# Two of 25 columns picked by matrix products in layer 0, and one column in every fourth attention group fetched by ScalarE

## The chip, the cores and the metric

The program runs on one core of one Trainium2 chip. The metric is the device time of one execution in microseconds; the time before is the median of three runs. A row of the trace names an engine: PE is TensorE, DVE is VectorE, ACT is ScalarE, POOL is GpSimd, SP is SyncE.

## The reference, cut to what matters

12500 nodes with 64 features, 400000 edges sorted by destination. Three message passings over all edges follow one another, with a normalisation of the nodes between them:

```
h = relu(layernorm(x))
msg = relu(h[src] + edge_attr @ Wl + bl)                # layer 0, 64 columns for each edge
x = x + (h + segment_sum(msg, dst)) @ Wn + bn
h = relu(layernorm(x))
# twice (attention layers): t = h @ W.T, 4 heads of 16 columns, and two scores for each node
alpha = leaky_relu(a_src[src] + a_dst[dst] + a_edge)
out = segment_sum(softmax_over_dst(alpha) * t[src], dst) + b   # then a batch norm
```

The costly part is to bring the row of the source node (`h[src]`, `t[src]`) to each of the 400000 edges: 64 numbers of 4 bytes in layer 0, 72 in the attention layers.

## The kernel before, in words

**Tiling.** Partition p holds the edges p*3125 to p*3125+3124. They are worked through in 125 groups of G = 25 columns, so a group is 128 x 25 edges. Loops run over quads of four groups (q = 0 to 3), 31 quads, and group 124 by itself at the end. Four buffers `rows_g[q]` take the gathered rows.

**Layer 0 (`message_edges`, L662).** GpSimd gathers one column of a group by one indirect DMA (L819), 25 for a group, 24 where q is 0: there SyncE fetches the 25th column by 128 small DMAs of one row each, 32 in each of four groups (`fetch_rows`, L277). GpSimd starts group g when group g-4 has been projected. TensorE projects a group in two parts of 13 and 12 columns: one product for each column with the edge's attributes (L856), and on top of it a product with the identity that adds the gathered rows (L864). There is one PSUM area `proj` for this, so each part waits until ScalarE has taken the part before it out by a Relu into `terms` (L899). VectorE then runs the segmented sum over a group (`scan`, L999), ScalarE copies it out in the order of the edges (L903) and stores it (L905), and lays out the flags of the next group (`keeps`, L895), which needs the scan to be over, since there is one `keeps`. Engines take their instructions in the order of the program.

**Counting.** In the first 60 groups of layer 0 the edges of each node are counted besides: VectorE makes two one-hot tiles for two groups of edges in each group (`make_hot`, L1007 and L1009, two slots), and TensorE multiplies them (25 products each, L873). After 15 quads `between` does the last five, turns the counts into places by a trip through HBM, and works out which edges the attention layers pick.

**The attention layers (`attention_edges`, L1349).** GpSimd gathers 22 columns of a group (L1476), 21 where q is 0, where SyncE fetches the 22nd. TensorE picks the other three (`pick`, L1489): the node table lies in SBUF as three bf16 pieces, 98 node columns in 14 runs of 7, and 42 products of 476 columns with a one-hot matrix (14 runs by 3 pieces) bring for each edge the seven rows of its run. VectorE masks the right one out of seven (L1572) and adds up (L1574); it makes the one-hot for the next group (L1566) out of the run numbers that TensorE spreads (L1486) from a `lane` tile (L1562). Scores (L1590 to L1614), exponentials on ScalarE (L1525, L1526), a product (L1618) and a scan (L1621) follow; ScalarE copies and stores the rows (L1531 to L1535).

**Nodes.** Between the layers the last edge's sums of each node are gathered (L1290, L1695), projected and normalised. `x_nodes` and `h_nodes` stay in SBUF from the setup through layer 0.

Of the kernel before, what the change touches and what calls it, by code (L numbers as in the profile page):

```python
# [8 lines left out]
D = 64  # L9
# [17 lines left out]
QHALF = QUADS // 2  # L27
# [41 lines left out]
PIECE_PARTS = slices((28, 28, 28, 14))  # L69

# [38 lines left out]
class Memory:  # L109


    def __init__(self, nc, ctx, ins):
# [11 lines left out]

        self.row_idx_in = ctx.enter_context(nc.semaphore("row_idx_in"))

        self.gathered = [ctx.enter_context(nc.semaphore(f"gathered{q}")) for q in range(AHEAD)]

# [56 lines left out]
        self.pick_run = sb("pick_run", [P, GROUPS, PICKS])  # L185
# [9 lines left out]
        self.row_idx = sb("row_idx", [1, P], I32)  # L195
        self.psum = ctx.enter_context(nc.psum_tensor("psum", [P, 4096], F32))

    def pieces(self, J):
# [6 lines left out]
        return v[:, J.start * n:J.stop * n].rearrange("p (j s c) -> p j s c", s=PIECES, c=ACC)  # L205

# [45 lines left out]
def alone(q):  # L252

    return q == 0


def tiles_of(q, last, whole):

    return whole if last or not alone(q) else whole - 1
# [12 lines left out]
def tiles_earlier(q, layer):  # L272

    return tiles_in(q, G) + layer * tiles_in(q, FEW)
# [387 lines left out]
def message_edges(nc, m, ctx, unordered):  # L662
# [36 lines left out]
    ranges_in = sem("ranges_in")  # L699
    fix_in = sem("fix_in")  # L700
# [14 lines left out]
    pick_src = m.area(at + 500, GROUPS, PICKS, dt=I32)  # L715
    pick_place = m.area(at + 500 + GROUPS * PICKS, GROUPS, PICKS)
    SPLIT = ((0, 13), (13, G))
    proj = m.psum[:, 0:13 * D]
    terms = m.psum[:, 1024:1024 + D * W].rearrange("p (c g) -> p c g", c=D)
    BANK = 8  # L720

    READY = 8
    lanes = m.psum[:, 3072:3072 + LO]
# [17 lines left out]
    ps_ends = m.psum[0:ACC, 1024:1024 + 2 * P].rearrange("p (a b) -> p a b", a=2)  # L741
    ps_ext = m.psum[0:D, 1536:1536 + 2 * PROJ].rearrange("p (a b) -> p a b", a=2)
    ps_c = m.psum[:, 2048:2048 + 2 * H].rearrange("p (a b) -> p a b", a=2)
    ps_w = m.psum[:, 2048 + 2 * H:2048 + 2 * H + 1]

    with nc.Block() as blk:

        @blk.sync
        def _(sp):
# [3 lines left out]
            def load_row_idx(g):  # L753
                sp.dma_start(m.row_idx[:, :], row_v[bass.ds(g * G + G - 1, 1), :], allow_slow_non_contiguous=True).then_inc(m.row_idx_in, 16)
# [5 lines left out]
            sp.dma_start(ew_all, m.edge_w.rearrange("(p f) -> p f", p=P)).then_inc(ew_in, 16)  # L760

            def stream(edge_attr):
# [3 lines left out]
                def more_idx(q, i):  # L766
                    sp.wait_ge(gathered[q], 16 * tiles_before(q, i, False, G))
                    sp.sem_inc(m.turn, 1)
                    load_idx(q, 4 * i + q + AHEAD)
# [1159 lines left out]
```

## Time and profile before

| | |
|---|---|
| median of 3 runs | 11637.88 us (11636.06 to 11639.77) |
| profiled execution, its time | 11660.12 us |
| its span | 11658.3 us |
| mean granted TensorE clock | 0.824 |
| busy: PE / DVE / ACT / POOL | 8873.5 / 6949.6 / 2552.1 / 8617.9 us |
| HBM traffic | 825 MB by DMA, mean 71 GB/s |

The span runs from the first to the last instruction; the execution's time is 1.8 us more. A busy PE counts its pipelined ends, and two kinds of POOL time stand apart: busy, and "issue", a gap of 0.3 us before each gather in which nothing that the profile shows is waited for. A granted clock of 1.00 is 2.4 GHz, 0.50 is 1.2 GHz; a number between is a mix over the stretch.

### The profile page before, as it was taken

The numbers are of one execution on the slowest core, as the hardware profiler recorded it, in microseconds if no ns is written. First come the engines' busy times: TensorE is split into PE (matmuls) and PEld (weight loads), VectorE is DVE, ScalarE is ACT, GpSimd is POOL, SyncE is SP. The second block draws the span as 40 slices with busy tenths as digits, with TensorE's granted clock in tenths as the row PEclk, the third lists the DMA queues.
The fourth block names the chain that finished last, engine by engine and source line by source line (L and its number), as shares of the span: only waits on it lengthen the run. The fifth ranks groups of instructions, "written<-read, shape, count | busy, mean of one in ns | idle before, by whom it ended". The sixth has DMA issues, their size and how long they took to land. (4 is left out here: it accounts for less than half of the span.)

```text
span 11658.3 us, 161734 instructions
## 1 busy us (share of the span) xinstructions
PE 8873.5 (76%) x44423; PEld 4949.6 (42%) x44423; DVE 6949.6 (60%) x7451; ACT 2552.1 (22%) x2473; POOL 8617.9 (74%) x9040
## 2 busy tenths in 40 slices
PE   3555555444544459999999999936999999999992
PEld 2444444333333334444444444413444444444441
DVE  5554545111111138887777777744888777777774
ACT  1222222222222112222222222211222222222220
POOL 6777777777777667777777777766777777777775
PEclk8666666555555569999999999966999999999996
DMA  5333333333333212222222222221222222222222
GB/s 140 81 81 78 83 78 81 81 79 82 78 83 78 54 39 68 68 68 68 68 68 65 68 68 67 66 52 36 71 68 68 68 65 68 68 65 68 68 67 64
DMA packets 544660, 825.34 MB, mean 71 GB/s; under 512 B 338537, under 2 KB 343244, under 8 KB 535114
## 3 DMA queue, kind: packets, MB, share of 16 engines
q0 software_dynamic: 288992, 313.48, 14.9%
q10 hardware_dynamic: 75996, 339.97, 7.6%
q1 hardware_dynamic: 179118, 167.17, 6.4%
q14 instruction: 533, 4.37, 0.1%
q8 instruction: 21, 0.34, 0.0%
HBM read 462.89 MB, written 361.81 MB: 71 GB/s over the span
## 5 line engine op out<-in xcount | busy, mean ns | idle before, releaser
L1476 POOL DMA_INDIRECT stream<-att_table,idx x4092 | 3874.4, 947 | 1248.4 <-issue 1248.4
L819 POOL DMA_INDIRECT work<-relu_table,idx x3094 | 2933.6, 948 | 952.4 <-issue 943.5
L864 PE MATMUL psum<-work,ident 128*128 128x512 f32 x1000 | 743.7, 899 | 1681.8 <-DMA work<-relu_table,idx 1378.5
L999 DVE TENSOR_TENSOR_SCAN work<-work,psum 128x1664 f32<-128x1664 f32 x125 | 452.6, 3621 | 2606.2 <-ACT psum L899 2606.2
L1476 POOL DMA_INDIRECT work<-att_table,idx x1346 | 1275.2, 947 | 453.4 <-issue 409.9
L1494 PE MATMUL psum<-h_nodes,dst_hi 128*128 128x476 bf16 x6000 | 1269.9, 366 | 186.7 <-DVE dst_hi L1566 186.4
L1494 PE MATMUL psum<-h_nodes,dst_lo 128*128 128x476 bf16 x6000 | 1259.5, 364 | 0.0
L1494 PE MATMUL psum<-h_nodes,one_hot 128*128 128x476 bf16 x6000 | 1258.5, 364 | 0.0
L856 PE MATMUL psum<-w_edge,stream 65*128 65x64 f32 x6250 | 1072.4, 349 | 179.2 <-ACT psum L899 179.2
L856 PEld LDWEIGHTS psum<-w_edge,stream 65*128 65x128 f32 x6250 | 1033.1, 261 | 340.8 <-ACT psum L899 339.1
L864 PEld LDWEIGHTS psum<-work,ident 128*128 128x128 f32 x1000 | 295.0, 325 | 1957.0 <-DMA work<-relu_table,idx 1273.0
L1621 DVE TENSOR_TENSOR_SCAN work<-work,psum 128x1768 f32<-128x1768 f32 x250 | 959.2, 3837 | 22.8
L1494 PE MATMUL psum<-one_hot,dst_lo 128*128 128x476 bf16 x4500 | 954.6, 364 | 0.0
L1494 PE MATMUL psum<-one_hot 128*128 128x476 bf16 x4500 | 954.1, 364 | 0.0
L1494 PE MATMUL psum<-one_hot,dst_hi 128*128 128x476 bf16 x4500 | 953.9, 364 | 0.0
L1494 PEld LDWEIGHTS psum<-h_nodes,dst_hi 128*128 128x128 bf16 x6000 | 567.8, 96 | 868.8 <-DVE dst_hi L1566 250.0
L1532 ACT ACTIVATE work<-work 128x1700 f32<-128x1700 f32 x250 | 864.0, 3456 | 0.0
L1494 PEld LDWEIGHTS psum<-h_nodes,one_hot 128*128 128x128 bf16 x6000 | 575.6, 96 | 642.7
L1494 PEld LDWEIGHTS psum<-h_nodes,dst_lo 128*128 128x128 bf16 x6000 | 577.1, 96 | 592.9
L1525 ACT ACTIVATE psum<-work 128x100 f32<-128x100 f32 x250 | 64.5, 258 | 3479.5 <-DVE work L1614 3479.5
L1618 DVE TENSOR_TENSOR psum<-stream,psum 128x1700 f32<-128x1700 f32 x186 | 602.8, 3241 | 352.0 <-ACT work L1526 352.0
L899 ACT ACTIVATE psum<-psum 128x832 f32<-128x832 f32 x250 | 205.4, 821 | 2484.4 <-PE psum L864 2484.4
(270 smaller groups left out, 9911.2 us busy)
## 6 DMA issues: line engine op xcount, KB each, us to landing
edge_rows<-work ACTq DMA_DIRECT2D x250, 900.0 KB
work<-att_table SPq DMA_DIRECT2D x7936, 0.3 KB
stream<-in_edge_attr SPq DMA_DIRECT2D x125, 800.0 KB
edge_sums<-work ACTq DMA_DIRECT2D x125, 800.0 KB, 3.5
stream<-att_table,idx POOLq DMA_INDIRECT x4092
work<-relu_table SPq DMA_DIRECT2D x3968, 0.2 KB
work<-relu_table,idx POOLq DMA_INDIRECT x3094
work<-att_table,idx POOLq DMA_INDIRECT x1346
```

Source lines behind the costliest of these rows:

```text
L819: pool.indirect_dma_start(rows_g[q][:, t, :], None, m.relu_table, bass.IndirectOffsetOnAxis(m.idx[:, q, t:t + 1], 0)).then_inc(gathered[q] ...
L856: nc.tensor.matmul(proj[:, (t - lo) * D:(t - lo + 1) * D], attr[k][:, t, :], m.w_edge[:, :], start=(t - lo) % BANK == 0, stop=False)
L864: last_one = nc.tensor.matmul(proj[:, (t - lo) * D:(end - lo) * D], m.ident[:, :], rows_g[q][:, t:end, :].rearrange("p g c -> p (g c)"), s ...
L899: nc.scalar.activation(terms[:, :, 1 + lo:1 + hi], proj[:, 0:(hi - lo) * D].rearrange("p (g c) -> p c g", c=D), ACT.Relu).then_inc(relued, 1)
L999: nc.vector.tensor_tensor_scan(sums[k].rearrange("p c g -> p (c g)"), keeps.rearrange("p c g -> p (c g)"), terms.rearrange("p c g -> p (c ...
L1476: pool.indirect_dma_start(rows_g[q][:, t, :], None, m.att_table, bass.IndirectOffsetOnAxis(m.idx[:, q, t:t + 1], 0)).then_inc(gathered[q], 16)
L1494: done = nc.tensor.matmul(ps_rows[c], hots[c][:, b, :], pieces[:, :, piece, :], start=b == 0 and piece == 0, stop=b == RUNS - 1 and piece ...
L1525: nc.scalar.activation(weights[:, :, 1:W], args[:, 1, :, 1:W], ACT.Exp)
L1532: nc.scalar.activation(rows_out[k][:, :, 0:ACC], sums[k][:, :, 1:W].rearrange("p c g -> p g c"), ACT.Copy).then_inc(rows_ready, 1)
L1618: nc.vector.tensor_tensor(by_head(terms)[:, :, :, 1:W], by_head(rows_g[q][:, :, 0:ACC].rearrange("p g c -> p c g")), along(weights[:, :, 1 ...
L1621: nc.vector.tensor_tensor_scan(flat(sums[k]), flat(factors), flat(terms), 0.0, ALU.mult, ALU.add).then_inc(scanned, 1)
```

## The change

In layer 0 GpSimd gathers 23 columns of a group instead of 25 (22 where q is 0, SyncE's column is now number 22). TensorE picks the last two, as in the attention layers: a copy of `h_nodes`, split into three bf16 pieces at the start by ScalarE and VectorE in eight parts, lies over `h_nodes` and `x_nodes` themselves (both are loaded again from HBM before the node stage of layer 0). A pick has 42 products of 448 columns, into one PSUM area for both. The projection goes in four parts of 7, 6, 6 and 6 columns, with the picks of the next group laid between them. Counting goes at 2, 1, 2, 1 one-hots a group over 80 groups instead of two over 60. In the attention layers, where q is 2, ScalarE fetches the 22nd column by 128 one-row DMAs, in pieces of 16, 20, 16, 12, 24, 16 and 24 rows laid behind its other work. The numbers of runs and masks of all picks are worked out at the start rather than in `between`. Semaphores that the layers share are counted on.

```diff
+COUNTS = (2, 1, 2, 1)
+QHALF = (GROUPS - 1) // sum(COUNTS)
+PICKS_0 = 2
+FEW_0 = G - PICKS_0
...
 def tiles_of(q, last, whole):
-    return whole if last or not alone(q) else whole - 1
+    return whole if last or not (alone(q) or whole == FEW and by_act(q)) else whole - 1
...
+    SPLIT = ((0, 7), (7, 13), (13, 19), (19, G))
+    SPLITS = len(SPLIT)
+    proj = m.psum[:, 0:7 * D]
+    ps_rows = m.psum[:, 512:512 + RUN * D].rearrange("p (r c) -> p r c", r=RUN)
...
 # gpsimd
-                pool.wait_ge(projected, 2 * (4 * i + q) + 2)
+                pool.wait_ge(projected, SPLITS * (4 * i + q + 1))
...
 # tensor
+            def pick(g, c, first=0, end=RUNS):
+                if first == 0:
+                    pe.wait_ge(m.hot_ready, PICKS_0 * g + c + 1)
+                    pe.wait_ge(taken, PICKS_0 * g + c + 1)
+                for b in range(first, end):
+                    pieces = m.relu_pieces(slice(b * RUN, (b + 1) * RUN))
+                    for piece in range(PIECES):
+                        done = nc.tensor.matmul(ps_rows, hots[c][:, b, :], pieces[:, :, piece, :], ...)
+                if end == RUNS:
+                    done.then_inc(m.picked, 1)
...
+            def project_part(q, g, i, part, last):
+                k = q % 2
+                lo, hi = SPLIT[part]
+                if part == 0:
+                    pe.wait_ge(attr_in[k], 16 * (2 * i + q // 2 + 1))
+                pe.wait_ge(relued, SPLITS * g + part + 1)
+                for t in range(lo, hi):
+                    nc.tensor.matmul(proj[...], attr[k][:, t, :], m.w_edge[:, :], ...)
+                if part == 0:
+                    pe.wait_ge(gathered[q], 16 * tiles_before(q, i, last, FEW_0))
+                if part == SPLITS - 1:
+                    pe.wait_ge(combined, PICKS_0 * (g + 1))
+                    ...
+                nc.tensor.matmul(proj[...], m.ident[:, :], rows_g[q][:, lo:hi, :], ...).then_inc(projected, 1)
...
             def project(q, g, i, last=False):
+                project_part(q, g, i, 0, last)
+                if not last:
+                    pick(g + 1, 0, 0, RUNS // 2)
+                project_part(q, g, i, 1, last)
+                if not last:
+                    pick(g + 1, 0, RUNS // 2, RUNS)
+                project_part(q, g, i, 2, last)
+                if not last:
+                    spread_lane(g + 2)
+                    pick(g + 1, 1)
+                project_part(q, g, i, 3, last)
...
             def first(q, g, i):
                 project(q, g, i)
-                for slot in range(2):
-                    count_up(slot, 2 * g + slot + 1)
+                pe.wait_ge(hot, sum(COUNTS) * i + sum(COUNTS[0:q + 1]))
+                for n in range(COUNTS[q]):
+                    ...
+                    count_up(nth % 2, sum(COUNTS) * i + nth + 1)
...
 # scalar, before the loop
+            for b, J in enumerate(RELU_PARTS):
+                rest = rests[b % 2][:, 0:width(J), :]
+                if b > 1:
+                    act.wait_ge(m.split, b - 1)
+                nc.scalar.activation(rest, m.h_nodes[:, J, :], ACT.Copy).then_inc(rest_ready, 1)
+                act.wait_ge(rest_ready, b + 1)
+                nc.scalar.activation(m.relu_pieces(J)[:, :, 0, :], rest, ACT.Copy).then_inc(m.first_piece, 1)
+                act.wait_ge(m.first_rest, b + 1)
+                nc.scalar.activation(m.relu_pieces(J)[:, :, 1, :], rest, ACT.Copy).then_inc(m.second_piece, 1)
...
 # vector
+            def take_picked(q, g, c):
+                dve.wait_ge(m.picked, PICKS_0 * g + c + 1)
+                ...
+                nc.vector.tensor_tensor(chosen, ps_rows, along(mask, 2, D), ALU.mult).then_inc(taken, 1)
+                dve.drain()
+                nc.vector.tensor_reduce(rows_g[q][:, FEW_0 + c, :], ...).then_inc(combined, 1)
+                dve.drain()
...
+            def next_picks(q, g):
+                for c in range(PICKS_0):
+                    take_picked((q + 1) % AHEAD, g + 1, c)
+                    make_pick_hot(g + 2, c)
+                lane_of(g + 3)
...
             def first(q, g, i):
-                for slot in range(2):
-                    make_hot(slot, 2 * g + slot, 2 * g + slot + 1)
+                next_picks(q, g)
+                for n in range(COUNTS[q]):
+                    nth = sum(COUNTS[0:q]) + n
+                    make_hot(nth % 2, sum(COUNTS) * i + nth, ...)
                 scan(q, g, i)
+            def second(q, g, i, last=False):
+                if not last:
+                    next_picks(q, g)
+                scan(q, g, i)
...
 # message_nodes, sync
+            sp.dma_start(m.h_nodes[:, :, :], m.relu_table.rearrange("(p j) c -> p j c", p=NP)).then_inc(h_in, 16)
+            for p, cols, rows in x_rows:
+                sp.dma_start(m.x_nodes[p, cols, :], rows).then_inc(x_in, 16)
...
 # attention_edges, scalar
+            def fetch(lo, hi):
+                _, nodes = nc.values_load_multi_w_load_instructions(m.act_idx[0:1, lo:hi], ...)
+                for e, node in enumerate(nodes):
+                    act.dma_start(rows_g[2][lo + e:lo + e + 1, FEW - 1, :], m.att_table[bass.ds(node, 1), :]).then_inc(act_rows_in, 16)
...
                 if not last:
                     lay_out(1 - k, g + 1, n + k)
+                if not last and (q < 2 or ahead and q == 3):
+                    fetch(*((64, 80), (100, 116), None, (24, 40))[q])
...
                 act.dma_start(out_v[:, bass.ds(g * G, G), :], rows_out[k]).then_inc(stored[k], 16)
+                if q == 2 and ahead:
+                    wait_act_idx(i + 1)
+                if q < 2 or ahead:
+                    fetch(*((80, 100), (116, 128), (0, 24), (40, 64))[q])
```

## Rows read from the trace of the kernel before

**Rows 1.** Page, part 5: line, engine, operation, count, busy us, mean ns, idle before.

```profile
L1476 POOL DMA_INDIRECT stream<-att_table,idx x4092 | 3874.4, 947 | 1248.4 <-issue 1248.4
L819 POOL DMA_INDIRECT work<-relu_table,idx x3094 | 2933.6, 948 | 952.4 <-issue 943.5
```

**Rows 2.** Waits, whole span: waiting instruction, its releaser, us in total, times, longest.

```profile
PE psum L864 <- DMA work<-relu_table,idx: 1378.5, 100, 17.7
DVE work L1604 <- DMA stream<-att_table,idx: 365.2, 129, 3.6
```

**Rows 3.** Windows: stretch, length, busy us (count) by engine, granted clock, DMA share, GB/s.

```profile
1000.00:2000.00 1000.00, 537.83 (x3535) 426.73 (x3533) 525.50 (x213) 204.67 (x128) 756.01 (x800) 0.63 0.33 79
3000.00:3500.00 500.00, 246.21 (x928) 184.04 (x928) 62.42 (x32) 103.86 (x65) 377.98 (x401) 0.53 0.34 81
6000.00:7000.00 1000.00, 968.97 (x4849) 469.22 (x4848) 785.55 (x961) 239.54 (x265) 756.40 (x799) 1.00 0.28 67
```

**Rows 4.** Timeline near 1000 us, layer 0 with counting: start us, us, engine, line.

```profile
1000.82 0.85 ACT L899 ACTIVATE psum<-psum 128x832 f32<-128x832 f32 x1 [11.89 <-PE psum L864]
1001.72 2.89 PE L856 MATMUL psum<-w_edge,stream 65*128 65x64 f32 x24 [0.94 <-ACT psum L899]
...
1004.45 2.38 PE L864 MATMUL psum<-work,ident 128*128 128x512 f32 x4
...
1007.69 3.62 DVE L999 TENSOR_TENSOR_SCAN work<-work,psum 128x1664 f32<-128x1664 f32 x1 [11.88 <-ACT psum L899]
...
1011.35 3.25 ACT L903 ACTIVATE work<-work 128x1600 f32<-128x1600 f32 x1 [3.69 <-DVE work L999]
...
1011.64 2.71 DVE L1007 TENSOR_TENSOR one_hot<-dst_hi,psum 128x2450 bf16<-128x2450 f32 x1
...
1015.23 1.54 ACT L895 ACTIVATE work<-keep 128x1600 f32 x1 [0.63 <-ACT work L903]
...
1017.66 2.70 DVE L1007 TENSOR_TENSOR one_hot<-dst_hi,psum 128x2450 bf16<-128x2450 f32 x1
```

**Rows 5.** Timeline near 6000 us, attention layer.

```profile
6000.47 14.21 SPq L284 DMA_DIRECT2D work<-att_table  x32
...
6005.17 0.65 DVE L1572 TENSOR_TENSOR work<-psum,pick_mask 128x476 f32<-128x476 f32 x1
...
6006.98 2.03 DVE L1566 TENSOR_TENSOR dst_lo<-psum,run_of 128x1792 bf16<-128x1792 f32 x1
...
6012.67 0.54 DVE L1562 COPY chunk_tmp<-pick_run 128x384 f32 x1
...
6014.51 5.04 PE L1494 MATMUL psum<-h_nodes,dst_lo 128*128 128x476 bf16 x24
6019.39 3.82 PE L1494 MATMUL psum<-one_hot,dst_lo 128*128 128x476 bf16 x18
```

**Rows 6.** Timeline in `between` and near 3015 us.

```profile
1947.94 2.90 PE L873 MATMUL psum<-one_hot 128*98 128x128 bf16 x25 [8.14 <-DVE one_hot L1009]
...
1979.58 1.55 ACT L895 ACTIVATE work<-keep 128x1600 f32 x1 [34.81 <-issue]
...
3014.73 5.38 PE L856 MATMUL psum<-w_edge,stream 65*128 65x64 f32 x24 [0.94 <-ACT psum L899]
```

**Rows 7.** Window from just before the end of a run of products.

```profile
4331.00:4337.00 6.00, 0.38 (x2) 0.00 (x0) 0.00 (x0) 0.00 (x0) 4.55 (x5) 0.95 0.17 32
```

**Rows 8.** Timeline of the start, and the last scan of layer 0.

```profile
6.36 0.65 ACTq L391 DMA_DIRECT2D heads<-in_L_gnn_as  x1
...
61.10 21.50 ACTq L919 DMA_DIRECT2D edge_sums<-blank  x1
...
3954.43 3.62 DVE L999 TENSOR_TENSOR_SCAN work<-work,psum 128x1664 f32<-128x1664 f32 x1 [28.61 <-ACT psum L899]
```

**Rows 9.** Lines by form: the split of the table for the attention layers.

```profile
L1188 ACT ACTIVATE psum<-work 128x1792 f32<-128x1792 f32 x6 | 10.0, 1667 | 26.8 <-DMA h_aside<-h_nodes 14.5 <-DVE h_nodes L1201 8.8 <-DVEq L1216 3.5
L1199 DVE TENSOR_TENSOR psum<-psum,h_nodes 128x1904 f32<-128x1904 f32 x4 | 8.6, 2150 | 26.2 <-ACT h_nodes L1190 26.2
```

More of the change, by code:

```diff
@@ new lines, in spread_lane @@
+            def spread_lane(g):
+                pe.wait_ge(m.lane_ready, g + 1)
+                for c in range(PICKS_0):
+                    done = nc.tensor.matmul(ps_lane[:, c, :], lane[:, c, :], m.ident[:, :], start=True, stop=True)
+                done.then_inc(m.spread, 1)
+            def pick(g, c, first=0, end=RUNS):
[5 more added lines that the diff above has]
+                    for piece in range(PIECES):
+                        done = nc.tensor.matmul(ps_rows, hots[c][:, b, :], pieces[:, :, piece, :],
+                                                start=b == 0 and piece == 0, stop=b == RUNS - 1 and piece == PIECES - 1)
+                if end == RUNS:
+                    done.then_inc(m.picked, 1)
@@ L886, in between @@
                 nc.tensor.matmul(ps_before, m.before[0:HI, 0:HI], run_count[:, LO - 1:LO], start=True, stop=True).then_inc(before_ready, 1)
+            pe.wait_ge(m.split, len(RELU_PARTS))
+            spread_lane(0)
+            pick(0, 0)
+            spread_lane(1)
+            pick(0, 1)
             run_halves(pe, first, between, project)
@@ L896, in body @@
                 act.wait_ge(terms_free, g + 1)
-                for half, (lo, hi) in enumerate(SPLIT):
-                    act.wait_ge(projected, READY + 2 * g + half + 1)
+                for part, (lo, hi) in enumerate(SPLIT):
+                    act.wait_ge(projected, READY + SPLITS * g + part + 1)
                     nc.scalar.activation(terms[:, :, 1 + lo:1 + hi],
@@ new lines, in _, with lane_of, make_pick_hot @@
+            dve.drain()
+            def lane_of(g):
+                numbers = m.pick_run[:, bass.ds(g, 1), FEW_0 - FEW:PICKS].rearrange("p g c -> p (g c)")
+                nc.vector.tensor_copy(lane, along(numbers, 2, P)).then_inc(m.lane_ready, 1)
+            def make_pick_hot(g, c):
+                dve.wait_ge(m.spread, g + 1)
+                nc.vector.tensor_tensor(hots[c], along(ps_lane[:, c, :], 1, RUNS), along(m.run_of[:, :], 2, P),
+                                        ALU.is_equal).then_inc(m.hot_ready, 1)
@@ L1060, in between @@
                 nc.vector.tensor_copy(m.last_row[:, :], found)
-            run_halves(dve, first, between, scan)
+            run_halves(dve, first, between, second)
             dve.wait_ge(fix_in, 16)
@@ L1369, in attention_edges @@
     stored = [sem(f"stored{k}") for k in range(2)]
[L1370 to L1373 removed]
+    lanes_0 = GROUPS + 2 + layer * GROUPS
+    spreads_0 = GROUPS + 1 + layer * GROUPS
+    hots_0 = PICKS_0 * (GROUPS + 1) + layer * PICKS * GROUPS
+    picks_0 = PICKS_0 * GROUPS + layer * PICKS * GROUPS
     W = G + 1
@@ L1601, in body @@
                     dve.wait_ge(rows_in, 16 * P * (i + 1))
+                if by_act(q) and not last:
+                    dve.wait_ge(act_rows_in, 16 * P * (i + 1))
                 by_edge = rows_g[q][:, 0:FEW, ACC:ROW].rearrange("p g h -> p h g")
```

241 lines of the change are left out of this document (155 added, 86 removed).

## The prediction

> **What bounds the kernel now.** I read the costliest groups of the page first. POOL's gathers stand at the top, and the gap before each is "issue", not a wait: in layer 0 (2933.6 + 952.4) / 3094 = 1.256 us a gather, in the attention layers (3874.4 + 1248.4) / 4092 = 1.252 us [rows 1]. A mean group of layer 0 has 24.75 gathers, so 31.1 us; one of the attention layers 21.75, so 27.2 us. The waits say who is late: TensorE's identity product waits 1378.5 us for gathers in layer 0, VectorE's first score 365.2 us in the attention layers [rows 2]. The windows give the room elsewhere: around 1000 us PE is busy 54% at clock 0.63, around 3000 us 49% at 0.53, and in the attention layers 97% at 1.00 [rows 3]. So POOL ends last in all three, with much room in layer 0 and hardly any in the attention layers.
>
> **What is removed.** Layer 0 loses 250 gathers, 250 x 1.256 = 314 us of POOL; the attention layers lose 31 each, 62 x 1.252 = 78 us. POOL's own pace in layer 0 becomes 22.75 x 1.256 = 28.6 us a group. If POOL still ended last everywhere, the gain would be 392 us. The question is what the rest needs for a group.
>
> **What is added in layer 0, as sums.** A pick has 42 products of 448 columns. In the attention layers 24 of 476 columns take 6019.39 - 6014.51 = 4.88 us, 0.203 each [rows 5]; by columns 0.191, so 8.04 us a pick, 16.1 us for two. At full clock twelve columns of the projection take 1004.45 - 1001.72 = 2.73 us, 0.23 each, 5.7 for 25 [rows 4]. The identity product of a part of 384 columns I put at 0.9 us, between 0.7 and 1.2: the pair of rows 4, 512 and 256 columns, takes 2.38 at a mixed clock, 1.2 for 384. With 0.45 for the spread, PE has 26 us of work a group, 29 with counting. That is beside 28.6 and looks balanced. Sums don't decide here, though, since the order of instructions ties the engines into a ring.
>
> **The ring.** Start at the end of pick (g+1, 1) on PE, t = 0, warm clock, no counting:
> - VectorE masks, adds up and makes the next one-hot: from 6005.17 to 6006.98 + 2.03 it is 3.84 us [rows 5]; the lane tile, a copy of 256 elements, I put at 0.4 (0.2 to 0.6). Only then does `scan(g)` come in its program: 3.62 us [rows 4]. t = 7.9.
> - ScalarE must see that scan: copy out 3.25, store, `keeps` 1.54. From the scan's end (1011.31) to the end of `keeps` (1016.77) it is 5.46 us [rows 4]. The first Relu of group g+1 has 448 columns where one of 832 takes 0.85 [rows 4]; I put 0.5. t = 13.9.
> - PE can't begin part 1 of group g+1 before this Relu, having one `proj`. It has done part 3, part 0 and half a pick by 9.5 and stands for 4.5 us. Then part 1 (6 x 0.23 + 0.9 = 2.25), the other half of the pick 4.02, part 2 2.25, spread 0.45, pick (g+2, 1) 8.04: 17.0 us. t = 30.9, and the ring is closed.
>
> So T(0) = 31.0 us with small latencies, over POOL's 28.6 and level with the 31.1 of now: the 45 groups without counting gain nothing.
>
> **Counting lies in the ring.** In `first`, the one-hots stand between `next_picks` and `scan`; before, they stood ahead of the scan too, but nothing of the group waited for a pick, and VectorE had them made in the 16 us in which everybody waited for gathers. One costs 1017.66 - 1011.64 = 6.02 us [rows 4]. By ScalarE's way T(1) = 37.0 and T(2) = 43.0. PE has a second way: it waits for the group's one-hots before part 0 of the next. At n = 1 they are ready at 10.2, counting takes 2.9 at the lower clock [rows 6], part 0 some 3.3 (2.6 warm, 4.9 cold: twelve columns take 5.38 there against 2.89) [rows 4, 6], half a pick 4.2: 20.6 against ScalarE's 19.9. T(1) = 38.3 with a little cold in the rest. At n = 2: 16.2, counting 4.7, part 0 2.9, half a pick 4.2, 28.0 against 25.9: T(2) = 45.5. They alternate 2, 1, 2, 1, mean 41.9, between 40.0 (warm, ScalarE's way) and 45.5 (cold up to the second half of the pick).
>
> **The clock.** After PE's last product at 4331.4 the granted clock is 0.95 over 4331 to 4337, so it fell to 1.2 GHz some 5 us after [rows 7]. In the groups that count PE stands 8 and 14 us and will start cold; that is in the numbers above. [...] If it falls, the first 3 to 4 us after the gap run at half pace, 1.7 to 2 us, and I take 1.5 for all: T(0) = 32.5, between 31.0 and 35.5. The Trainium skill ("TensorE: Matmul & The Clock Gate", "HAM oscillation") says that long waits between bursts of products put the clock back and every burst then starts slow. By that rule every group would pay, 0.5 us more than I take, 20 us in the sum; the trace agrees that idle time drops the clock (0.95 over that stretch), and no row shows a gap of 4.5 us in dense work.
>
> **Once-only parts.** ScalarE is held by the issue at L919 until 82.6 [rows 8]. Then comes the split: for 14 columns three copies of 896 elements (1667 ns for 1792 [rows 9], so 0.9) and one subtraction between them (1.1, as VectorE's one-hot of 1792 takes 2.03 [rows 5]), 4.0 us, 28 for all; 6 us of masks; a first one-hot, two picks partly cold (10 and 8) and the first group: pick (1, 1) ends near 165 (150 to 180). POOL has four groups ahead, so this is in the ring's account alone. `between` keeps ScalarE's `keeps` waiting 34.81 us where it usually is 0.63 [rows 4, 6]; it was largely hidden by the gathers and now is not: 38 with the cold part 0 after it (33 to 45). The last group has no picks: three Relu waits and a scan, 27. Loading x and h again moves 6.4 MB beside 24 gathers (24 x 1.25 = 30 us [rows 1]) for which the first addition waits. At the 79 GB/s of rows 3 it would take 81 us and be 50 late; the queues moved that little because little was asked, so I take 4, between 0 and 50.
>
> **The sum for layer 0.** 165 + 80 x 41.9 + 38 + 43 x 32.5 + 27 = 4980 us to the end of the last scan. Now it is 3954.43 + 3.62 = 3958 [rows 8]. So +1022.
>
> **The attention layers.** POOL goes from 27.2 to 26.9 us a group (21.5 gathers). PE needs 126 x 0.203 = 25.6 and 0.7 for the spread, 26.3, so it still fits. ScalarE gets 32 row fetches a group. On SP 32 take 14.21 us, 0.44 each [rows 5]; with two loads of the numbers (an estimate of 1.5 each from the gaps around SP's) and its 7 to 8 us of work ScalarE comes to 25. In the worst place (24 rows after the store where q is 3) the next exponentials are up to 1 us late, and VectorE has 365.2 / 129 = 2.8 us in the groups in which it waits [rows 2]. Gain 78, less 4: -74. As other end I take the 0.65 us that ScalarE's own small DMA issues cost at the start [rows 8]; it stands among the rivals. Program length and table loads I put at nothing, POOL's pace covering them.
>
> The profiled execution took 11660.1 us, 22 above the median. 11660.1 + 1022 - 74 + 4 (reloading x) = 12612 for a profiled one, 12590 beside the median.
>
> **Rivals.**
> - *A, POOL still ends last.* The ring isn't one, since engines reach far enough ahead: then sums decide, PE's 26 to 29 against POOL's 28.6, and the time is 11638 - 392 + 20 = 11270. For it: the sums fit closely, and VectorE (4 + 4 + 9 us a group) has half its time free. Against: `scan(g)` stands behind the take of pick (g+1, 1) in one program, and rows 4 show `keeps` starting 3.9 us after the scan that freed it, behind a copy on the same engine. It decides where T is under 28.6; the time breaks even at a mean T of (3958 + 74 - 165 - 38 - 27) / 123 = 30.9. The Trainium skill ("PSUM — Partial Sum Buffer") states that the queues of ScalarE, VectorE and GpSimd are strict FIFO, which is the rule against this rival and against the change; were it not so, the 11270 would stand. Chance 0.08.
> - *B, ScalarE's row fetches end last in the attention layers.* At 0.65 us 32 rows are 20.8, with loads and its own work 31.8 a group, 4.6 over 27.2: 250 x 4.6 = 1150 more in place of the 74 gained, 13810. Against: the rate of SP's dynamic fetches, a like instruction, is 0.44. Chance 0.06.
> - *C, TensorE's clock stays low through the ring in layer 0.* Half of PE's 17 us in it at half speed adds 8.5 a group in 80 and 7 in 43: 981 more, 13570. For it: 0.63 and 0.53 in layer 0 now [rows 3], with PE busy half the time. Against: a cold pick is dense work, and dense work brought 1.00 in the attention layers. Chance 0.08.
> - *The forecast*, ring with a mostly warm clock in its dense part: 0.78.
>
> **How the numbers follow.** With the low ends (40.0, 31.0, 150, 33) layer 0 ends at 155 + 3200 + 33 + 1333 + 27, 790 over now, in all 12350. With the high ends (45.5, 35.5) at +1454 it is about 13030. I give 12350 to 13050, which leaves out A, B, most of C and little of the rest. Faster (by over 0.2%, about what the runs can tell from no change): A, 0.08. Within 0.2%: 0.01. Slower: the rest, 0.91.
>
> **What would show it.** In the changed trace PE's columns of part 1 wait for ACT's Relu, not for gathers; POOL waits for `projected` with gaps each group; scans of layer 0 lie 38 and 45 us apart in turn up to group 80 and about 32 after; layer 0 ends near 4980; the clock is under 1.00 at each counting. In the attention layers scans are 26.9 apart. I am wrong if POOL shows "issue" alone through layer 0 (A), if the exponentials wait behind DMA issues (B), or if a pick takes 15 us rather than 8 throughout (C).

## The result, and the profile after

The changed kernel takes 12604.2 us (median; 12600.3 to 12606.7) beside 11638.8 us of the kernel before (11636.1 to 11640.1): a ratio of 1.0827, with an interval of 1.0814 to 1.084. The forecast was 12590. The profiled execution took 12606.7 us with a span of 12604.8, so 946.5 us more than the span before. The median lies 14 us over the forecast although the span fits, since I took off the 22 us by which the profiled execution of the kernel before stood above its median; that of the changed kernel stands only 2 us above.

Page, part 5, of the changed kernel: the gathers of layer 0, as in [rows 1], and the two new lines that matter.

```profile
L866 POOL DMA_INDIRECT work<-relu_table,idx x2844 | 2690.5, 946 | 2095.1 <-issue 1245.3
L1131 DVE TENSOR_TENSOR x_nodes<-psum,pick_mask 128x448 f32<-128x448 f32 x250 | 156.2, 625 | 2489.3 <-PE psum L909 2475.6
...
L950 PE MATMUL psum<-one_hot 128*98 128x128 bf16 x3125 | 323.0, 296 | 931.8 <-DVE one_hot L1159 931.8
```

The 250 gathers are gone from layer 0 (3094 became 2844) and their busy time with them, 2933.6 to 2690.5. But the idle time ahead of a gather of layer 0 went from 952.4 to 2095.1: GpSimd waits now, and the gathers are waited for by nobody. VectorE stands 2476 us for picks in layer 0, where the kernel before makes none, and TensorE 932 us for one-hots, where it was 21 us.

The waits of the changed kernel from 400 to 3400 us, the stretch with counting:

```profile
DVE x_nodes L1131 <- PE psum L909: 1455.0, 147, 15.6
...
ACT work L987 <- DVE work L1149: 1040.2, 73, 17.3
...
PE psum L950 <- DVE one_hot L1159: 824.3, 73, 14.3
...
POOL work L866 <- PE psum L930: 607.9, 55, 14.8
```

In [rows 2] TensorE waited for gathers. Here VectorE waits for TensorE, ScalarE and TensorE for VectorE, and GpSimd for TensorE. The stretch has 73 groups: VectorE waits for a pick twice in each, ScalarE and TensorE wait once by these lines, GpSimd in 55 of them, and each waits for the next. That is what a ring looks like in this view. Windows of the changed kernel, with counting, without, and in attention layer 1 (columns as in [rows 3]):

```profile
1000.00:2000.00 1000.00, 728.26 (x4524) 492.33 (x4522) 486.91 (x292) 165.54 (x148) 524.50 (x556) 0.82 0.24 59
3700.00:4500.00 800.00, 715.82 (x3580) 430.10 (x3578) 272.48 (x220) 165.49 (x149) 528.35 (x561) 0.87 0.31 75
6000.00:7000.00 1000.00, 987.61 (x4927) 480.12 (x4926) 797.16 (x969) 244.19 (x273) 756.05 (x801) 0.99 0.28 68
```

No engine of layer 0 is full: with counting TensorE is busy 73%, VectorE 49%, GpSimd 52%. Reading "the busiest engine bounds it" from this row would be wrong.

One turn of the ring, from the timeline of the changed kernel near 2000 us (group with one one-hot):

```profile
2006.42 3.00 PE L909 MATMUL psum<-x_nodes 128*128 128x448 bf16 x15
...
2009.55 0.62 DVE L1131 TENSOR_TENSOR x_nodes<-psum,pick_mask 128x448 f32<-128x448 f32 x1 [6.01 <-PE psum L909]
...
2011.28 2.02 DVE L1124 TENSOR_TENSOR x_nodes<-psum,run_of 128x1792 bf16<-128x1792 f32 x1
...
2013.42 2.70 DVE L1157 TENSOR_TENSOR one_hot<-dst_hi,psum 128x2450 bf16<-128x2450 f32 x1
...
2016.04 3.48 DVE L1159 TENSOR_TENSOR one_hot<-dst_lo,psum 128x3200 bf16<-128x3200 f32 x1
...
2019.43 3.61 DVE L1149 TENSOR_TENSOR_SCAN work<-work,psum 128x1664 f32<-128x1664 f32 x1
...
2019.66 2.88 PE L950 MATMUL psum<-one_hot 128*98 128x128 bf16 x25 [8.25 <-DVE one_hot L1159]
...
2023.08 3.23 ACT L987 ACTIVATE work<-work 128x1600 f32<-128x1600 f32 x1 [11.16 <-DVE work L1149]
...
2026.92 6.03 PE L909 MATMUL psum<-h_nodes,x_nodes 128*128 128x448 bf16 x21
...
2026.95 1.54 ACT L979 ACTIVATE work<-keep 128x1600 f32 x1 [0.63 <-ACT work L987]
...
2028.39 0.53 ACT L983 ACTIVATE psum<-psum 128x448 f32<-128x448 f32 x1
...
2032.79 1.45 PE L922 MATMUL psum<-w_edge,stream 65*128 65x64 f32 x12
...
2041.17 5.27 PE L909 MATMUL psum<-h_nodes,x_nodes 128*128 128x448 bf16 x27
...
2049.41 0.63 DVE L1131 TENSOR_TENSOR x_nodes<-psum,pick_mask 128x448 f32<-128x448 f32 x1 [6.01 <-PE psum L909]
```

Follow it down: the take of the second pick (2009.55), the next pick's one-hot, the counting one-hot in two instructions, only then the scan; then the copy out, `keeps`, the first Relu, part 1 of the projection (2032.79), and a whole pick (from 2041.17), whose take is the next at 2049.41. From take to take it is 39.9 us, and no step from the take to `keeps` begins more than 0.7 us after the one that releases it. The bracket of 11.16 at the copy out isn't a delay in the ring: it says how long ScalarE had nothing while VectorE made one-hots.

Two rows here are the counting's second price. TensorE, idle 8.25 us, counts at 2.88 us for 25 products (as in [rows 6]) and then needs 6.03 us for 21 products of the pick, which are 4.14 us after 2107.99. Part 1 could have begun at 2028.9, when its Relu was done; it began at 2032.8, behind the slow products.

Where the 946.5 us are, all from the starts and ends of scans in both traces: layer 0 to the end of its last scan +977.5 (3958.05 became 4935.51), the node stage behind it +11.4 (390.1 became 401.5), attention layer 1 from its first scan to the end of its last -17.2 (3341.3 became 3324.1), the node stage between +3.2, attention layer 2 -26.5 (3342.3 became 3315.8), the end -2.

### The profile page after: what moved, and what is told of

The parts are those of the page before. It is cut to its first block and busy times, and to the rows that moved or that the text cites. A ratio compares the mean times of both kernels' runs of the same rounds, so it can differ in the third digit from the quotient of the medians.

```text
span 12604.8 us, 211775 instructions
## 1 busy us (share of the span) xinstructions
PE 10608.3 (84%) x55427; PEld 5836.8 (46%) x55427; DVE 7865.6 (62%) x8347; ACT 2598.5 (21%) x2745; POOL 8304.7 (66%) x8728
## 5 line engine op out<-in xcount | busy, mean ns | idle before, releaser
L1632 POOL DMA_INDIRECT stream<-att_table,idx x4030 | 3809.7, 945 | 1229.4 <-issue 1229.4
L866 POOL DMA_INDIRECT work<-relu_table,idx x2844 | 2690.5, 946 | 2095.1 <-issue 1245.3
L1131 DVE TENSOR_TENSOR x_nodes<-psum,pick_mask 128x448 f32<-128x448 f32 x250 | 156.2, 625 | 2489.3 <-PE psum L909 2475.6
L909 PE MATMUL psum<-h_nodes,x_nodes 128*128 128x448 bf16 x6750 | 1447.9, 372 | 2.5 <-DVE x_nodes L1124 2.1
L1650 PE MATMUL psum<-h_nodes,dst_hi 128*128 128x476 bf16 x6000 | 1301.2, 372 | 143.2 <-DVE dst_hi L1755 143.0
L950 PE MATMUL psum<-one_hot 128*98 128x128 bf16 x3125 | 323.0, 296 | 931.8 <-DVE one_hot L1159 931.8
L909 PEld LDWEIGHTS psum<-h_nodes,x_nodes 128*128 128x128 bf16 x6750 | 696.5, 103 | 765.2 <-issue 248.8
L922 PE MATMUL psum<-w_edge,stream 65*128 65x64 f32 x6250 | 849.7, 291 | 172.8 <-ACT psum L983 172.8
L922 PEld LDWEIGHTS psum<-w_edge,stream 65*128 65x128 f32 x6250 | 841.5, 209 | 258.9 <-ACT psum L983 229.1
L909 PE MATMUL psum<-x_nodes 128*128 128x448 bf16 x3750 | 770.6, 359 | 0.0
```

The lines of the kernel that those rows point to most:

```text
L866: pool.indirect_dma_start(rows_g[q][:, t, :], None, m.relu_table, bass.IndirectOffsetOnAxis(m.idx[:, q, t:t + 1], 0)).then_inc(gathered[q] ...
L909: done = nc.tensor.matmul(ps_rows, hots[c][:, b, :], pieces[:, :, piece, :], start=b == 0 and piece == 0, stop=b == RUNS - 1 and piece == ...
L922: nc.tensor.matmul(proj[:, (t - lo) * D:(t - lo + 1) * D], attr[k][:, t, :], m.w_edge[:, :], start=t == lo, stop=False)
L950: done = nc.tensor.matmul(ps_count, hi_hot[:, slot, t, :], lo_hot[:, slot, t, :], start=False, stop=close and t == G - 1)
L1131: nc.vector.tensor_tensor(chosen, ps_rows, along(mask, 2, D), ALU.mult).then_inc(taken, 1)
L1632: pool.indirect_dma_start(rows_g[q][:, t, :], None, m.att_table, bass.IndirectOffsetOnAxis(m.idx[:, q, t:t + 1], 0)).then_inc(gathered[q], 16)
```

## The experiments

**The one-hots of counting ahead of the picks.** This takes the one-hots out of the ring and leaves everything else.

```diff
             def first(q, g, i):
-                next_picks(q, g)
                 for n in range(COUNTS[q]):
                     ...make_hot(...)
+                next_picks(q, g)
                 scan(q, g, i)
```

> Changed kernel, with the counting one-hots of a group of layer 0 made by VectorE ahead of the takes of the next group's picks instead of between those and the scan. Same instructions, same sums on every engine. Ring theory (a pick's end, VectorE's take, one-hot, counting one-hots and scan, ScalarE's copies and Relu, TensorE's parts and next pick follow one another once a group): the 6.02 us of each one-hot go into the 15 us in which VectorE waits for a pick, so the counting groups fall from 40.9 to 33 to 34 us, level with the others, and the time from 12604 to about 12050 (11980 to 12150). Load theory (the engines simply have too much to do in these groups, or disturb each other in PSUM and SBUF): the groups stay at 40.9 and the time at 12604.

Measured: 11967.8 us (11965.6 to 11973.6), 636 under the changed kernel, 1.0281 of the kernel before (1.0263 to 1.0298). The scans of the counting groups lie 33.1 apart in place of 40.9, those of the others 32.5 in place of 32.9: 79 x 7.8 = 616 of the 636. So the one-hots cost what they cost because of the place of a few lines. The time is 12 us below its range, though 33.1 is within the 33 to 34 expected. The 616 us alone would give 11988; the first scan begins 7 us earlier besides, and the groups behind the counting give 17. Windows of this kernel:

```profile
1000.00:2000.00 1000.00, 901.91 (x5552) 582.46 (x5549) 613.15 (x365) 202.29 (x181) 649.70 (x689) 0.91 0.30 74
```

The counting stretch now has clock 0.91 where it had 0.82, as TensorE no longer stands 8 and 14 us for one-hots. In the mean 1.5 one-hots of 6.0 us left the ring of a group, 9.0 us, and 7.8 came back.

**The scan ahead of the second take.** The last part of the projection goes into the second pick after 4 of its 14 runs, and VectorE scans before it takes that pick. The one-hots stay between the first take and the scan.

```diff
 # tensor
-                    pick(g + 1, 1)
+                    pick(g + 1, 1, 0, 4)
                 project_part(q, g, i, 3, last)
+                if not last:
+                    pick(g + 1, 1, 4, RUNS)
 # vector
-                next_picks(q, g)
+                next_pick(q, g, 0)
                 ...
                 scan(q, g, i)
+                next_pick(q, g, 1)
```

> Changed kernel, with the last projection part laid inside the second pick (after 4 of its 14 runs), and VectorE's scan ahead of the take of that pick; the counting one-hots stay right before the scan. Ring theory: the second pick (8 us) and its take leave the ring, which becomes spread, first one-hot 2.0, counting one-hots 6.02 n, scan 3.6, ScalarE 6.0, parts 1 and 2 with half a pick 8.9: 20.8 + 6.0 n, so 32.9 at n = 2, 26.8 at n = 1, 20.8 at 0. GpSimd's 28.6 then ends last where n is 0, a mean near 31 holds where it counts: layer 0 near 3970 in place of 4935, the time near 11640 (11550 to 11800). Load theory: 12604, as the sums are the same.

Measured: 11490.8 us (11487.1 to 11497.9), 0.987 of the kernel before (0.9853 to 0.9886). Counting groups fell to 30.2 us and the others to 26.9. That is under GpSimd's 28.6 because GpSimd had built up a lead: through the counting a scan starts some 100 us after the last gather of its group has ended, and at the end of layer 0 only 21 us after. The first 16 groups behind `between` lie 24.6 us apart, the last ones 28.6. The same picks, the same products and the same one-hots as in the changed kernel cost 1113 us less by order alone. Again it came out below its range, by 59 us. The groups with two one-hots are as said (32.3 to 32.6, said 32.9). The miss lies in GpSimd's 28.6, which I had put on the groups behind the counting without its lead (44 groups, 1.7 us less each), and in the counting groups' mean, said near 31.

**Both.**

```diff
             def first(q, g, i):
+                for n in range(COUNTS[q]): ...make_hot(...)
                 next_pick(q, g, 0)
-                for n in range(COUNTS[q]): ...make_hot(...)
                 scan(q, g, i)
                 next_pick(q, g, 1)
```

> Changed kernel with both orders: counting one-hots first, last projection part inside the second pick, scan ahead of the second take. Ring theory: no ring is over 28.6 us, so GpSimd's gathers (22.75 x 1.256) or TensorE's sum with counting (29 or so) end last: groups of 28.6 to 29.8, layer 0 ends at 3700 to 3820, the time is 11350 to 11500, below the kernel before (11639). Load theory: near 12604.

Measured: 11313.8 us (11307.0 to 11317.0), 0.9718 of the kernel before (0.9702 to 0.9734), a little below its range and 44 over rival A's 11270. Groups lie 27.8 us apart with counting and 27.4 without. Both means hold a stretch in which GpSimd's lead is used up (27.2 in the first 40 groups, 24.6 in the first 8 behind `between`) and one near 28.5, GpSimd's own pace. Waits of this kernel from 400 to 3400 us:

```profile
POOL work L866 <- issue: 730.8, 2397, 0.3
ACT work L989 <- DVE work L1151: 399.3, 107, 3.8
```

GpSimd no longer waits for anybody (longest gap 0.3 us where it was 18.3), and the wait at ScalarE's copy out fell from 17.3 to 3.8 at the longest. This is the state that the sum over engines had described; in layer 0 the changed kernel lacked nothing but the order.

**TensorE's gap filled.** In the 44 groups behind the counting, 26 products of 320 columns stand between the half pick and part 1. They go into a free PSUM area and nobody uses them. If the clock were no part of T(0), the time of a group without counting, the time would be the same or longer. The edit also makes TensorE wait once more at the end of `between`.

```diff
                     pick(g + 1, 0, 0, RUNS // 2)
+                if fill and not last:
+                    for _ in range(FILL):      # 26
+                        nc.tensor.matmul(ps_spare, hots[0][:, 0, :], ..., start=True, stop=True)
                 project_part(q, g, i, 1, last)
```

> Changed kernel; in the 44 groups after counting TensorE makes 26 more products of 320 columns into a PSUM bank that nobody reads, where it stands still for 4 to 5 us before part 1 (3.5 us at full clock). They compute nothing that is used. Clock theory (the idle stretch sends the clock to 1.2 GHz and part 1 and the half pick after it run slow): the groups fall from 32.9 to 31.0 us and the time by 80 us, to 12525. Rival (the clock's fall costs nothing, the 32.9 come from elsewhere): no change, or the filling delays part 1 and the time rises by up to 60.

Measured: 12518.6 us (12511.1 to 12533.1), 86 under the changed kernel; the scans of these groups lie 30.8 apart in place of 32.9, which is 88 us, and the pitch across `between` is 4.6 us longer (85.5 in place of 80.9). More work made it faster. The same stretch of a group, first in the changed kernel, then in this one (TensorE alone):

```profile
4025.57 5.12 PE L909 MATMUL psum<-h_nodes,x_nodes 128*128 128x448 bf16 x21
4033.55 2.10 PE L922 MATMUL psum<-w_edge,stream 65*128 65x64 f32 x12 [2.87 <-ACT psum L983]
4035.44 1.59 PE L930 MATMUL psum<-work,ident 128*128 128x384 f32 x2
4036.83 2.45 PE L909 MATMUL psum<-h_nodes,x_nodes 128*128 128x448 bf16 x6
4039.07 4.06 PE L909 MATMUL psum<-x_nodes 128*128 128x448 bf16 x15
```

```profile
3991.99 4.81 PE L911 MATMUL psum<-h_nodes,x_nodes 128*128 128x448 bf16 x21
3996.63 3.69 PE L941 MATMUL psum<-h_nodes,x_nodes 128*128 128x320 bf16 x26
4000.16 1.45 PE L924 MATMUL psum<-w_edge,stream 65*128 65x64 f32 x12
4001.45 0.86 PE L932 MATMUL psum<-work,ident 128*128 128x384 f32 x2
4002.15 1.30 PE L911 MATMUL psum<-h_nodes,x_nodes 128*128 128x448 bf16 x6
4003.28 3.00 PE L911 MATMUL psum<-x_nodes 128*128 128x448 bf16 x15
```

After 2.87 us without work the six columns of part 1 (two records each, x12) take 2.10 us in place of 1.45, the addition 1.59 in place of 0.86, six products 2.45 in place of 1.30, fifteen 4.06 in place of 3.00: about 3.6 us in this group, and 2.05 in the mean of all. The granted clock from 3700 to 4500 us went from 0.87 to 0.95. Windows of the changed kernel for the same group:

```profile
4024.00:4028.00 4.00, 4.00 (x12) 1.64 (x12) 3.78 (x2) 0.38 (x1) 3.08 (x4) 0.57 0.78 177
4034.00:4041.00 7.00, 7.00 (x24) 3.76 (x24) 0.00 (x0) 0.47 (x1) 5.47 (x6) 0.53 0.18 35
```

The clock was low twice here: from 4024 to 4028 too, ahead of the 2.87 us gap and behind a pause of only 0.56, which is why the 21 products at 4025.57 take 5.12 us and not 4.14. The unused products do away with the second low stretch and not with the first (4.81 us for the 21 products in the other kernel).

**ScalarE's fetch alone.** The kernel before with only the attention layers' part of the change, to weigh its share by itself.

```diff
 # kernel before
-    return whole if last or not alone(q) else whole - 1
+    return whole if last or not (alone(q) or whole == FEW and by_act(q)) else whole - 1
 # and the fetches of ScalarE, as in the change
```

> Kernel before with only the attention part of the change: ScalarE fetches the 22nd column where q is 2, in the same pieces. Late-exponentials theory (GpSimd's gathers shrink by 42 us a layer, but the fetch of 24 rows behind the store where q is 3 makes the next exponentials 4 us late each quad, so the last scan trails the last gather by 37 and 29 us in place of 13): gain 40 to 48 us, the time 11595 to 11602 beside 11642. Rival (the fetches are free and the loss in the changed kernel came from layer 0 or the node stages): gain 78, 11564. Rival (the fetches cost more than the gathers): no gain.

Measured: 11622.7 us (11613.8 to 11629.4), 40 under the kernel before, which took 11662.3 beside it, ratio 0.9967 (0.9955 to 0.998). It is a gain of 40 us, at the low end of what was expected (40 to 48), and about half of the 78 us that 62 gathers are worth. GpSimd does deliver: its gathers of an attention layer take 3359.6 us from first to last, 44 less than the 3403.7 of the kernel before. But the last scan comes 35 and 44 us after the last gather, where it was 12.6. The timeline of the changed kernel shows the place, a group with q = 3:

```profile
6500.35 9.79 ACTq L1685 DMA_DIRECT2D stream<-att_table  x24
...
6513.09 1.28 ACT L1695 ACT_TABLE_LOAD   x1 [16.73 <-issue]
...
6514.58 1.66 ACT L1696 ACTIVATE work<-work 128x1768 f32<-128x1768 f32 x1
...
6516.27 3.25 DVE L1809 TENSOR_TENSOR psum<-work,psum 128x1700 f32<-128x1700 f32 x1 [6.33 <-ACT work L1696]
```

The store is issued at 6496.5, and the first row fetch only at 6500.35: 3.4 us, in which the program has nothing but the loads of 24 row numbers into registers. The 24 fetches then last to 6510.1, each 0.41 us. Another 3 us pass without a record, where the loop over four groups begins anew; the table load comes at 6513.1, and VectorE stands 6.33 us for the exponentials. The scans of four groups lie 24.8, 25.0, 27.0 and 30.7 us apart: VectorE falls back by 4 us once in four groups.

**The same with 8 rows moved from q = 3 to q = 1**, so that ScalarE's pieces are 16, 20, 16, 20, 24, 16 and 16.

```diff
-                fetch(*((64, 80), (100, 116), None, (24, 40))[q])
+                fetch(*((56, 72), (92, 108), None, (24, 40))[q])
...
-                fetch(*((80, 100), (116, 128), (0, 24), (40, 64))[q])
+                fetch(*((72, 92), (108, 128), (0, 24), (40, 56))[q])
```

> The same with 8 rows moved from behind the store where q is 3 to behind the store where q is 1 (pieces of 16, 20, 16, 20, 24, 16, 16). Late-exponentials theory: the exponentials after the loop's turn come 3.5 us earlier, the trail after the last gather falls to 15 to 20 us, and the gain is 65 to 80 us: 11562 to 11577. Rival (the trail comes from the row DMAs in the queues, whose number is the same): as the kernel with the other pieces, 11598.

Measured: 11619.2 us (11611.4 to 11624.9), only 3 under the one before it, which the intervals don't tell apart. The edit did what it should where it was made. Waits from 5000 to 7000 us, first with the pieces of the change, then with the even ones:

```profile
DVE psum L1661 <- ACT work L1548: 250.8, 75, 6.1
...
DVE work L1647 <- DMA stream<-att_table: 5.9, 19, 0.5
```

```profile
DVE psum L1661 <- ACT work L1548: 183.8, 75, 4.2
...
DVE work L1647 <- DMA stream<-att_table: 70.0, 19, 3.9
```

The waits for exponentials fell by 67 us, and VectorE got 64 us of another wait in return: once in four groups, at q = 2, it now waits up to 3.9 us for the rows that ScalarE fetches itself, which land later when 8 of them are moved. The pitches became 24.8, 28.4, 26.9 and 27.0, whose sum is 107.1; from group 4 to 116 of the two layers four groups take 107.0 and 107.7, and with the pieces of the change 107.4 and 107.6.

What sets these 107 us isn't GpSimd's gathers, though 86 of them at 1.251 make 107.6. Take for each group the time from the end of its last gather to the start of its scan. In the kernel before this lag is 49 us at the start of an attention layer, falls by 4 us in four groups, and stays at 8.9 us from about group 40 on. Up to there four groups take 105.0 us, with TensorE busy 800.00 of the 800 us from 4400 to 5200; from there on they take 108.9, which is GpSimd's pace (87 x 1.252). With ScalarE's fetches in the pieces of the change it is still 45 and 54 us at group 116 of the two layers, with the even ones 27 and 47. VectorE doesn't wait for a gather any more, and the last scan comes that much later. So the rest of the kernel went from 105.0 us for four groups to about 107, near GpSimd's new pace, and that is where the missing part of the gain is. The waits seen there are the late exponentials, the late rows with the even pieces, and some 1.6 us once in four groups for the rows that SyncE fetches (28.6 us from 5000 to 7000, where it was 2.5). Which of them makes up the 2 to 3 us isn't shown.

The even pieces do give a little. From the first scan of attention layer 1 to the last of layer 2 it is 7052.9 us where it was 7060.1, and 7038.1 and 7038.5 in the two kernels below where the five with the pieces of the change and the new layer 0 take 7045.3 to 7054.4.

**Both, with the even pieces.**

> The kernel with both orders changed, with the even pieces. By the late-exponentials theory 20 to 35 us less than its 11314: 11280 to 11294. By the rival 11314.

Measured: 11308.7 us (11302.4 to 11313.3), 0.9697 of the kernel before (0.9684 to 0.971), 5 under the version with the pieces of the change and above its range (11280 to 11294). The two ran beside kernels before of 11642.3 and 11662.3 us, so 5 us between them say little; the ratios' intervals overlap. The miss is the same as just above.

**Both, even pieces, and the reload of x and h later.** SyncE waits for the gathered fix rows before it starts to load 6.4 MB.

```diff
+            sp.wait_ge(fix_ready, 1)
             sp.dma_start(m.h_nodes[:, :, :], m.relu_table...)
```

> The same, and SyncE loads x and h again only after VectorE has the fix rows (one wait more), not at the start of the node stage. Theory: the 6.4 MB of loads hold up GpSimd's first gather and its scatter of the fix rows there (6.06 us of waiting for them against 1.5 before), which made the node stage 11 us longer; with the wait 5 to 9 us come back. Rival: the loads then end too late for the addition to x, which waits for them, and the stage gets longer by up to 5 us; the scatter still meets the loads.

Measured: 11302.4 us (11301.4 to 11303.4), 0.9692 of the kernel before (0.9679 to 0.9705), the lowest median of all, though the interval overlaps that of the version without the wait. VectorE's rows in the node stage, first of the version without the wait, then with it:

```profile
3657.56 0.22 DVE L1488 TENSOR_TENSOR cols<-cols,psum 128x64 f32<-128x64 f32 x1 [6.22 <-DMA cols<-edge_sums,fix_from]
3675.65 6.74 DVE L1491 TENSOR_TENSOR x_nodes<-x_nodes,rows 128x6272 f32<-128x6272 f32 x1 [17.87 <-DMA x_nodes<-in_x]
3704.71 1.81 DVE L1498 TENSOR_TENSOR work<-work,h_nodes 128x1536 f32<-128x1536 f32 x1 [22.32 <-DMA work<-edge_sums,last_row]
```

```profile
3662.04 0.22 DVE L1489 TENSOR_TENSOR cols<-cols,psum 128x64 f32<-128x64 f32 x1 [1.23 <-DMA cols<-edge_sums,fix_from]
3688.37 6.69 DVE L1492 TENSOR_TENSOR x_nodes<-x_nodes,rows 128x6272 f32<-128x6272 f32 x1 [26.11 <-DMA x_nodes<-in_x]
3707.41 1.82 DVE L1499 TENSOR_TENSOR work<-work,h_nodes 128x1536 f32<-128x1536 f32 x1 [12.35 <-DMA work<-edge_sums,last_row]
```

The small fetch of the fix rows waits 1.23 us in place of 6.22. x comes later (26.11 in place of 17.87), which costs nothing, since the gathers of the last rows end after it all the same. From the last scan of layer 0 to the first of the attention layer it is 393.9 us in place of 401.8, 7.9 less. The stage is shown to be shorter (it is 400.0 to 401.8 us in all six kernels that load x and h at once); the total less so: the medians differ by 6, and layer 0 of this profiled execution ends 9.5 us later.

## Why the prediction was right

The span was predicted at 11658.3 + 952 and came out 5.5 us below that. The mechanism was right; that the number is so close is luck: layer 0 came out 44 us under its sum, the gain of the attention layers 30 us under what was said and the rest 9 over, and these cancelled.

- **What bounds it.** A ring through VectorE's program order, ScalarE's `keeps` and TensorE's parts, and not a sum over an engine: shown by the trace and by the first three experiments. The Trainium skill ("PSUM — Partial Sum Buffer") calls the queues of ScalarE, VectorE and GpSimd strict FIFO; the scan that stands behind a take and two one-hots in the timeline is that rule at work, and moving it ahead of the second take, with the last part of the projection inside that pick, gave back 1113 us.
- **T(0)**, said 32.5: 32.88 over 43 groups. The ring of 31.0 and the clock's 1.5 are both there: with the gap filled it is 30.8, so the fill gave back 2.05. By the Trainium skill's rule ("TensorE: Matmul & The Clock Gate", "HAM oscillation"), by which each burst starts slow, the sum would have had 2.0, nearer than my 1.5. Its pattern isn't what the trace shows: in 34 of 43 groups part 1 takes 1.9 to 2.8 us after a gap of 2.9 to 4.9; in the other nine the gap is 1.2 us, part 1 takes 1.55, and the half pick ahead of the gap takes 5.8 to 6.3 in place of 4.14. That a low stretch lasts 3 to 4 us stood in the prediction without a row; in the group shown above one lasts from 4034 to 4041 us.
- **T(1) and T(2)**, said 38.3 and 45.5, mean 41.9: from take to take they are 39.9 and 36.5, 43.2 and 44.3 (near 2000 us), and the mean over 79 groups is 40.93. T(1) is right in the mean, though its two kinds are 3.4 apart: after one one-hot's counting the half pick goes at 6.03 us in one and at 4.14 in the other. T(2) was the largest miss, 1.8 a group and with T(1) 77 us in all. The step that failed is "counting 4.7, part 0 2.9": from the first counting product (2065.52) to the half pick (2072.02) it is 6.5 us and not 7.6 (4.30 for the 50 products of counting, and 1.73 for part 0's seven columns, which take 1.77 at full clock). That is 1.1 of the 1.8; the rest I haven't traced. The scans lie 37.2 or 38.2 and 42.5 or 45.9 apart, about as said.
- **`between`**, said 38 on top of a counting group: 80.9 is 40.0 over the mean.
- **The start**, pick (1, 1) said near 165: its take is at 163.8. The first group adds 12 us of one-hots ahead of its scan, which I had left out. The end, said 27: 31.4 from the last take to the end of the last scan (4904.2 to 4935.5). The low end of the range takes 155 for the start where the text says 150, 5 us that change nothing.
- These give 163.8 + 12.1 + 79 x 40.93 + 80.9 + 43 x 32.88 + 31.4 = 4935.5 against 4980.
- **The attention layers**, said -74: -44. The failing step is the premise that GpSimd ends last there from the first group on (of TensorE it says "it still fits"), so that its shorter work is the gain. Its gathers did shorten, by 42.4 and 44.0 us. But in the kernel before the scans start each layer 49 us behind the gathers and catch up in about 40 groups, and in the changed one they stay some 40 to 48 behind, so the last scan ends 37.5 and 29.2 us after the last gather in place of 12.6. The smaller step is "the next exponentials are up to 1 us late". They are 4 to 6.3 us late once in four groups. The rate of 0.44 us a fetch was even a little high (0.41), so rival B's 0.65 falls. But the loads of 24 numbers take 3.4 us where I had 1.5, the loop's turn 3 us that I hadn't counted, and the table load of 1.28 us, put at nothing, stands behind them. How the 2 to 3 us for four groups divide among these the experiments left open.
- **Loading x and h again**, said +4: +11.4. The fetch of the fix rows, beside the load, arrives 4.6 us later, the scatter behind it takes 1.5 more to land, and one gather takes 6.62 us among others of 0.94. The changed kernel, then the kernel before:

```profile
4950.53 0.22 DVE L1483 TENSOR_TENSOR cols<-cols,psum 128x64 f32<-128x64 f32 x1 [6.06 <-DMA cols<-edge_sums,fix_from]
...
4967.75 6.69 DVE L1486 TENSOR_TENSOR x_nodes<-x_nodes,rows 128x6272 f32<-128x6272 f32 x1 [17.00 <-DMA x_nodes<-in_x]
...
4968.64 6.62 POOL L1439 DMA_INDIRECT work<-edge_sums,last_row  x1 [0.30 <-issue]
```

```profile
3968.51 0.22 DVE L1331 TENSOR_TENSOR cols<-cols,psum 128x64 f32<-128x64 f32 x1 [1.50 <-DMA cols<-edge_sums,fix_from]
3968.65 6.68 DVE L1333 TENSOR_TENSOR x_nodes<-x_nodes,rows 128x6272 f32<-128x6272 f32 x1
...
3969.01 7.19 POOL L1286 DMA_INDIRECT edge_sums<-cols,fix_to  x1 [2.31 <-DVE cols L1331]
```

  The long gather isn't the load's doing. In all ten traces the one GpSimd instruction of 6.3 to 7.2 us in this stage starts within VectorE's addition to x, which takes 6.7, and ends 0.8 us after it. In the kernel before, which loads nothing here, it is the scatter, behind which GpSimd would have to wait for the landing anyway; in the changed kernel the addition waits for x, and it is one of the gathers. Holding the load back, as the last experiment did, brought the fetch and the scatter back (1.23 us of waiting, and 6.69 in place of 9.10) and left the long gather (6.87).
- **The rivals.** A was wrong of the kernel as changed, but its 11270 is what the reordered kernel nearly reaches (11314, and 11302 with the later load). B: no fetch costs 0.65 us and nothing like its 1150 us is there, but ScalarE's fetches do slow the rest of these layers by 2 to 3 us in four groups. C, a clock low throughout, is refuted: a pick is 27 + 15 products from 2001.32 to 2009.26, 7.9 us at full clock, and the mean of the stretch, 0.82, comes from the gaps and a few us after each.

## What to carry to other kernels

Before an edit moves work from a full engine to an idle one, write down for one group which instruction releases which, engine by engine in program order, and close the loop: if the loop is longer than the full engine's share, it decides, however idle all engines look. When the profile shows every engine waiting once a group and none above three quarters busy, look for instructions in the loop that nobody in it needs (here a counting one-hot and a take ahead of a scan) and move those. Before you count an engine's shorter work as the gain, look at how far the work behind it lags over the whole stage: while the lag shrinks, or while nothing behind waits for the engine, something else sets the pace. Place a large load after, not beside, the small transfers that the critical path is waiting for.

## What was not expected of the hardware

- In dense TensorE work products ran slow behind a gap of 2.9 us (2.10 in place of 1.45 us for six columns), and in the same group also behind a pause of 0.56 us; 3.7 us of unused products in the gap made each group 2.05 us shorter in the mean.
- Row fetches by ScalarE from register addresses go at 0.41 us each, but about 3.4 us of register loads for 24 row numbers pass before the first.
- Beside a load of 6.4 MB a single indirect fetch arrived 4.6 us later. Beside VectorE's addition of two tiles of 6272 columns in SBUF (6.7 us) one GpSimd gather or scatter, which else takes 0.9 to 1.0, took 6.3 to 7.2 us, with the load and without.
